# VectorE's own ordering in two edge passes of a graph network: drains in place of semaphores

## The edit

In both edge passes VectorE's waits for its own semaphores are taken out, and a `drain` of VectorE stands in their places, one ahead of each dependent instruction. The increments that served only these waits go; those that other engines await are made once per batch, and the thresholds are rescaled. The scan of the weights' sums (`zrun`) moves from behind step 0 to behind step 1 of the value chain. In the second pass a semaphore `carry_read` tells GpSimd that the first sum of a batch has read its predecessor.

```diff
             def fill(n, k, b):
-                dve.wait_ge(q_filled, n * B + b)
-                nc.vector.scalar_tensor_tensor(q_now[:, b, :], q_now[:, (b - 1) % B, :], keepb[k][:, b:b + 1],
-                                               qb[k][:, b, :], ALU.mult, ALU.add).then_inc(q_filled, 1)
+                done = nc.vector.scalar_tensor_tensor(q_now[:, b, :], q_now[:, (b - 1) % B, :], keepb[k][:, b:b + 1],
+                                                      qb[k][:, b, :], ALU.mult, ALU.add)
+                if b == B - 1:
+                    done.then_inc(q_filled, 1)
...
             def batch_b(i, first):
...
-                    dve.wait_ge(prod_s, n + 1)
+                    dve.drain()
                     nc.vector.tensor_reduce(score[:, :, 1:CW].rearrange("p h t -> p t h"),
...
+                    dve.drain()
+                    if not last:
                         fill(n + 1, other, 0)
-                    dve.wait_ge(scan_s, n * 4 + 1)
-                    dve.wait_ge(scan_s, n * 4 + 2)
...
-                    nc.vector.tensor_tensor_scan(run_max, penb[k][:, 0:NH * CW], flat, 0.0, ALU.add, ALU.max)\
-                        .then_inc(scan_s, 1)
+                    nc.vector.tensor_tensor_scan(run_max, penb[k][:, 0:NH * CW], flat, 0.0, ALU.add, ALU.max)
+                    dve.drain()
                     if not last:
                         fill(n + 1, other, 1)
-                    dve.wait_ge(scan_s, n * 4 + 3)
...
+                    dve.drain()
                     if not last:
                         fill(n + 1, other, 2)
-                    dve.wait_ge(scan_s, n * 4 + 4)
                     nc.vector.tensor_tensor(dif, score, top, ALU.subtract).then_inc(dif_s, 1)
                     for b in range(3, AHEAD):
                         if not last:
+                            dve.drain()
                             fill(n + 1, other, b)
...
-                    dve.wait_ge(carried_s, n + 1)
+                    dve.drain()
                     nc.vector.tensor_tensor(probs_h[:, :, 0], probs_h[:, :, 0],
...
-                    dve.wait_ge(weighed_s, n + 1)
...
                     for b in range(B):
                         if b:
-                            dve.wait_ge(state_s, n * B + b)
-                        nc.vector.scalar_tensor_tensor(st[:, b, :], st[:, b - 1, :] if b else carried,
-                                                       keepb[k][:, b:b + 1], weighed[:, b, :], ALU.mult, ALU.add)\
-                            .then_inc(state_s, 1)
-                        if b == 0:
-                            dve.wait_ge(zcarry_s, n + 1)
+                            dve.drain()
+                        done = nc.vector.scalar_tensor_tensor(st[:, b, :], st[:, b - 1, :] if b else carried,
+                                                              keepb[k][:, b:b + 1], weighed[:, b, :], ALU.mult, ALU.add)
+                        if b == B - 1:
+                            done.then_inc(state_s, 1)
+                        if b == 1:
...
             def batch_d(i, first):
...
                     for b in range(B):
-                        dve.wait_ge(sum_s, n * B + b + 1)
-                        before = rows[k][:, b - 1, :] if b else rows[1 - k][:, B - 1, :]
-                        nc.vector.scalar_tensor_tensor(rows[k][:, b, :], before, keepd[k][:, b:b + 1], rows[k][:, b, :],
-                                                       ALU.mult, ALU.add).then_inc(sum_s, 1)
+                        dve.drain()
+                        behind = rows[k][:, b - 1, :] if b else rows[1 - k][:, B - 1, :]
+                        done = nc.vector.scalar_tensor_tensor(rows[k][:, b, :], behind, keepd[k][:, b:b + 1],
+                                                              rows[k][:, b, :], ALU.mult, ALU.add)
+                        if b == 0:
+                            done.then_inc(carry_read, 1)
+                        if b == B - 1:
+                            done.then_inc(sum_s, 1)
```

More of the change, by code:

```diff
@@ L408, in build @@
         prod_s, dif_s = sem("prod_s"), sem("dif_s")
-        scan_s = sem("scan_s")
         probs_s, top_out = sem("probs_s"), sem("top_out")
-        zcarry_s, zrun_s, z_out = sem("zcarry_s"), sem("zrun_s"), sem("z_out")
-        weighed_s, carried_s = sem("weighed_s"), sem("carried_s")
+        zrun_s, z_out = sem("zrun_s"), sem("z_out")
+        weighed_s = sem("weighed_s")
         state_s = sem("state_s")
@@ L459, in build @@
         rows_in, sums_out = sem2("rows_in"), sem2("sums_out")
-        sum_s = sem("sum_s")
+        sum_s, carry_read = sem("sum_s"), sem("carry_read")
         carry1_ps, sameT_s, row1_io, row1_s = (sem(n) for n in ("carry1_ps", "sameT_s", "row1_io", "row1_s"))
@@ L543, in store_b @@
             def store_b(n, k):
-                sp.wait_ge(state_s, n * B + B)
+                sp.wait_ge(state_s, n + 1)
                 settle(sp)
@@ L555, in batch_b @@
                     if not last_batch(n):
-                        sp.wait_ge(q_filled, n * B + 1)
-                        settle(sp)
+                        if not (first and k == 0):
+                            sp.wait_ge(q_filled, n)
+                            settle(sp)
                         sp.dma_start(qb[1 - k], q_rows[:, bass.ds(n * B + B, B), :]).then_inc(q_in[1 - k], 16)
@@ L592, in batch_d @@
                     n = i * 2 + k
-                    sp.wait_ge(sum_s, n * B + B + 1)
+                    sp.wait_ge(sum_s, n + 2)
                     settle(sp)
@@ L913, in batch_d @@
                         if b == B - 1 and not (first and k == 0):
-                            pool.wait_ge(sum_s, (n - 1) * B + 2)
+                            pool.wait_ge(carry_read, n)
                             settle(pool)
@@ L1017, in batch_b @@
                     if not (first and k == 0):
-                        act.wait_ge(state_s, n * B)
+                        act.wait_ge(state_s, n)
                         settle(act)
@@ L1121, in batch_d @@
                     if not first:
-                        act.wait_ge(sum_s, (n - 1) * B + 1)
+                        act.wait_ge(sum_s, n)
                         settle(act)
@@ L1207, in _ @@
             pe.wait_ge(chunk_act, 2)
-            pe.wait_ge(state_s, STEPS)
+            pe.wait_ge(state_s, BATCHES)
             pe.wait_ge(z_out, BATCHES)
@@ L1274, in _ @@
             pe.wait_ge(sameT_s, 1)
-            pe.wait_ge(sum_s, STEPS + 1)
+            pe.wait_ge(sum_s, BATCHES + 1)
             nc.tensor.matmul(ps[:, 1, 0:HID], sameT, rows[LAST][:, B - 1, :], start=True, stop=True)\
@@ L1541, in _ @@
             dve.wait_ge(q_first_in, 16)
-            nc.vector.tensor_copy(q_now[:, 0, :], q_first[:]).then_inc(q_filled, 1)
+            nc.vector.tensor_copy(q_now[:, 0, :], q_first[:])
             for b in range(1, B):
+                dve.drain()
                 fill(0, 0, b)
+            dve.drain()
             chunked = [0]
@@ L1577, in products @@
                 dve.wait_ge(kv_in[k], arrived)
-                dve.wait_ge(q_filled, n * B + b1)
                 keys = kvb[k][:, b0:b1, 0:HID]
@@ L1587, in _ @@
             AHEAD = 5
-            nc.vector.tensor_copy(score[:, :, 0], top[:, :, B]).then_inc(scan_s, 1)
+            nc.vector.tensor_copy(score[:, :, 0], top[:, :, B])
             def batch_b(i, first):
@@ L1595, in batch_b @@
                     st = stb[k][:, :, 0:HID]
-                    dve.wait_ge(prod_s, n + 1)
+                    dve.drain()
                     nc.vector.tensor_reduce(score[:, :, 1:CW].rearrange("p h t -> p t h"),
-                                            kvb[k][:, :, 0:HID].rearrange("p b (h d) -> p b h d", d=HD), AX.X, ALU.add)\
-                        .then_inc(scan_s, 1)
+                                            kvb[k][:, :, 0:HID].rearrange("p b (h d) -> p b h d", d=HD), AX.X, ALU.add)
                     last = last_batch(n)
@@ L1622, in batch_b @@
                                                  penb[k][:, 1:NH * CW + 1][:, ::-1], run_max[:, ::-1], 0.0,
-                                                 ALU.add, ALU.max).then_inc(scan_s, 1)
+                                                 ALU.add, ALU.max)
+                    dve.drain()
                     if not last:
                         fill(n + 1, other, 2)
-                    dve.wait_ge(scan_s, n * 4 + 4)
                     nc.vector.tensor_tensor(dif, score, top, ALU.subtract).then_inc(dif_s, 1)
@@ L1635, in batch_b @@
                                             stb[other][:, B - 1, 0:HID].rearrange("p (h d) -> p h d", d=HD),
-                                            spread(probs_h[:, :, 0], HD), ALU.mult).then_inc(carried_s, 1)
+                                            spread(probs_h[:, :, 0], HD), ALU.mult)
                     nc.vector.tensor_tensor(weighed.rearrange("p b (h d) -> p b h d", d=HD),
@@ L1640, in batch_b @@
```

(8 more changed lines are left out.)

## The program it belongs to

```python
# layer 0, edges plus one self loop for each node
e = jnp.sum(q[d_all] * k[s_all], axis=-1) / np.sqrt(HD)
m = jax.lax.stop_gradient(jax.ops.segment_max(e, d_all, num_segments=n))
p = jnp.exp(e - m[d_all])
z = jax.ops.segment_sum(p, d_all, num_segments=n)
agg = jax.ops.segment_sum((p / z[d_all])[:, :, None] * v[s_all], d_all, num_segments=n)
...
# layer 1
neigh = jax.ops.segment_sum(feat[src], dst, num_segments=feat.shape[0])
h = (1.0 + eps[0]) * feat + neigh
```

## Where the time went without the edit

| | before |
|---|---|
| time, median of 3 runs | 4883.47 us (4878.78 to 4883.74) |
| the profiled execution's time, its span | 4884.08 us, 4882.5 us |
| GpSimd (POOL) busy | 3446.2 us, 71% |
| VectorE (DVE) busy | 2739.6 us, 56% |
| ScalarE (ACT) busy | 531.9 us, 11% |
| TensorE (PE) busy | 494.0 us, 10% |
| VectorE busy between 330 and 2300 us (first edge pass within) | 1588.33 of 1970 us |
| VectorE busy between 2850 and 4800 us (second edge pass) | 545.49 of 1950 us |
| chain that ended last, largest engine shares | POOL 39%, issue 20%, DMA 19%, DVE 17% |

### Its profile

One profiled execution on the slowest core, in us unless ns is written; L12 is line 12 of the kernel. 1 busy time (PEld: TensorE's weight loads), 2 busy tenths in 40 slices (PEclk: granted clock), 3 DMA queues, 4 the chain that ended last, 5 costly groups with the idle time before them and its releaser, 6 DMA issues.

```text
span 4882.5 us, 24339 instructions
## 1 busy us (share of the span) xinstructions
PE 494.0 (10%) x2321; PEld 356.8 (7%) x2321; DVE 2739.6 (56%) x7628; ACT 531.9 (11%) x1453; POOL 3446.2 (71%) x3609
## 2 busy tenths in 40 slices
PE   4620000000000000000288100000000000000005
PEld 2410000000000000000166100000000000000003
DVE  7837888888888888888688222222222222222224
ACT  3410000000000000000166100000000000000001
POOL 4677777777777777777554577777777777777766
PEclk8665555555555555555599655555555555555558
DMA  9995666666666666666332233333333333333334
GB/s 347 382 374 192 213 213 213 213 215 213 213 213 213 213 213 215 213 213 213 121 85 80 78 103 103 103 103 104 103 103 103 103 103 103 104 103 103 103 98 136
DMA packets 233365, 810.28 MB, mean 166 GB/s; under 512 B 66752, under 2 KB 93408, under 8 KB 183102
## 3 DMA queue, kind: packets, MB, share of 16 engines
q1 hardware_dynamic: 79484, 463.98, 25.1%
q0 software_dynamic: 139072, 331.82, 23.9%
q10 hardware_dynamic: 14722, 13.70, 0.8%
HBM read 455.06 MB, written 354.21 MB: 166 GB/s over the span
## 4 chain that ended last, share of the span: by engine, by line
POOL 39%; issue 20%; DMA 19%; DVE 17%; PE 4%; ACT 1%; SPq 0%; POOLq 0%; DVEq 0%; ACTq 0%
POOL arena L627 38%; DVE arena L1808 8%; DMA q_edges<-arena 6%; DMA arena<-h_tab,idx 5%; DMA arena<-kv_tab,idx 4%; DVE ps L1598 2%; DMA states<-arena 2%; DVE arena L1651 2%; PE ps L1230 2%; DVE arena L1580 1%; PE ps L1241 1%; DVE ps L1637 1%; DMA arena<-states,node_idx 1%; DVE ps L1535 1%; DVE arena L1716 1%
## 5 line engine op out<-in xcount | busy, mean ns | idle before, releaser
L627 POOL DMA_INDIRECT arena<-h_tab,idx x1568 | 1490.1, 950 | 530.6 <-issue 475.8
L627 POOL DMA_INDIRECT arena<-kv_tab,idx x1568 | 1481.6, 945 | 504.3 <-issue 478.1
L1808 DVE SCALAR_TENSOR_TENSOR arena<-arena 128x128 f32<-128x128 f32 x1568 | 554.4, 354 | 1445.4 <-DMA arena<-h_tab,idx 1393.2
L1535 DVE SCALAR_TENSOR_TENSOR ps<-ps,arena 128x128 f32<-128x128 f32 x1567 | 543.9, 347 | 4.0
L1651 DVE SCALAR_TENSOR_TENSOR arena<-arena,ps 128x128 f32<-128x128 f32 x1568 | 528.4, 337 | 0.5
L1580 DVE TENSOR_TENSOR arena<-arena,ps 128x512 f32<-128x512 f32 x392 | 266.2, 680 | 323.3 <-DMA arena<-kv_tab,idx 323.3
L627 POOL DMA_INDIRECT arena<-states,node_idx x196 | 193.2, 986 | 150.0 <-DVE node_idx L1751 89.8
L1124 ACT COPY arena<-keep 128x16 f32 (+1 forms) x98 | 19.8, 203 | 1933.2 <-DVE arena L1808 1930.1
L1637 DVE TENSOR_TENSOR ps<-arena,ps 128x2048 f32<-128x2048 f32 x98 | 224.2, 2288 | 0.0
L1598 DVE TENSOR_REDUCE ps<-arena 128x128 f32<-128x2048 f32 x98 | 223.4, 2280 | 0.0
L1200 PE MATMUL ps<-arena,ones 128*128 128x512 f32 x4 | 3.7, 1077 | 2050.3 <-DVE arena L1557 2050.3
(11 more groups left out here) (228 smaller groups left out, 1840.0 us busy)
## 6 DMA issues: line engine op xcount, KB each, us to landing
states<-arena SPq DMA_DIRECT2D x98, 1152.0 KB, 4.9
q_edges<-arena SPq DMA_DIRECT2D x98, 1024.0 KB, 6.0
arena<-q_edges SPq DMA_DIRECT2D x98, 1024.0 KB, 7.5
states<-arena SPq DMA_DIRECT2D x98, 1024.0 KB, 4.1
arena<-kv_tab,idx POOLq DMA_INDIRECT x1568, 2.9
arena<-h_tab,idx POOLq DMA_INDIRECT x1568, 2.6
kv_tab<-arena ACTq DMA_DIRECT2D x14, 896.0 KB, 9.5
arena<-kv_tab SPq DMA_DIRECT2D x14, 448.0 KB, 4.6
```

The costliest lines, as they stand in the source:

```text
L627: pool.indirect_dma_start(to, None, tab, bass.IndirectOffsetOnAxis(ap=at, axis=0)).then_inc(done, 16)
L1535: nc.vector.scalar_tensor_tensor(q_now[:, b, :], q_now[:, (b - 1) % B, :], keepb[k][:, b:b + 1], qb[k][:, b, :], ALU.mult, ALU.add).then_i ...
L1808: nc.vector.scalar_tensor_tensor(rows[k][:, b, :], before, keepd[k][:, b:b + 1], rows[k][:, b, :], ALU.mult, ALU.add).then_inc(sum_s, 1)
```

## Timing with the edit

Run time went up by 0.73%.

The changed kernel takes 4917.92 us (4914.13 to 4918.9), the kernel before 4882.24 us in the same comparison: a ratio of 1.0073, 95% interval 1.0062 to 1.0084, or 36 us more. The profiled execution's span went from 4882.5 to 4916.3 us.

A forecast was written before the change was run, and what follows sets the result against it. The prediction took GpSimd's gathers to bound both edge passes: 22 drains at 0.13 us add 2.9 us a batch, inside VectorE's 3.3 us wait, so only 2 to 3 us at the pass ends show: 4886 us, between 4877 and 4935.

The forecast's parts named there:

- GpSimd's gathers pace both passes and VectorE has room: Both edge passes: 16 gathers make a 20 us batch; VectorE waits 3.3 us a batch in the first, 13.82 in the second.
- a drain loses the overlap with an independent neighbour: First pass: a drain ahead of a step also waits for the fill, losing about 0.09 us at some 22 drains a batch.
- a drain by itself costs 0.04 us: First pass: a drain's own cost, estimated from a semaphore-ordered dependent pair at 0.39 us pitch where one takes 0.35.
- the likeliest case: First pass: drains add 2.9 us a batch, just inside the 3.3 us wait; gathers keep their pace, 4886 us.
- within 0.2%: Whole kernel: time changes by no more than 0.2% either way, chance 0.64.
- The other side: First pass: at 0.10 us a drain, batches grow 4.2 us and VectorE paces; 88 us added, 4970 us; slower by over 0.2%: 0.29.
- the last batches of the passes: Ends of both passes: VectorE finishes a last batch after the last gather, exposing some 2 to 3 us in all.
- the second pass takes its longer chain for nothing: Second pass: the chain is serial either way, 0.385 us a step, with room for twice that.

## Looking back

### Why the prediction was right in its mechanism and low in its time

The main cause: the 22 drains in a first-pass batch made VectorE's batch 3.68 us longer, from 16.78 to 20.46 us or 0.167 us a drain on average, while the gathers of the kernel before deliver a batch in 20.2 us on average. Up to the gathers' pace the growth was free. What went over it, 0.33 us a batch on average (1958.9 to 1991.1 us from the first to the last score reduction, 97 batches), is 32.2 us of the 33.8 us by which the span grew. Of these, 97 x 20.46 - 1958.9 = 25.7 us are the drains' longer batch; the other 6.5 us are short idle times of VectorE for which the profile names no releaser. Two runs show it from both sides. With semaphores put back at nine of the 22 places the kernel took 4881.12 us, not to be told from the 4876.61 us of the kernel before beside it. With all drains kept and two of four key products left out it took 4880.12 us.

That GpSimd's gathers pace both passes and VectorE has room: right, for the kernel before. The room was 3.3 us a batch in the first pass, and with the change VectorE's waits for landings there are gone (323.3 us before, 0.2 us after, ahead of the key products).

That a drain loses the overlap with an independent neighbour, 0.09 us at each of 22 places: right, but for the one place between two fills, which depend on each other in either form and went from 0.74 to 0.79 us. Between a fill and the next step the start had been 0.09 us ahead of the fill's recorded end.

That a drain by itself costs 0.04 us, as a self-awaited semaphore does: wrong, and this is the term that failed. A step behind a drain starts 0.08 us after the recorded end of the instruction before it, twice the estimate. It was taken from a pair ordered by semaphores, since no row of the kernel before held a drain. The sum should have been 22 x (0.09 + 0.08) = 3.7 us and not 2.9 us, and 3.7 us is over the 3.3 us of room, by 0.4 us a batch or 39 us in 98 batches. So the likeliest case was put just on the wrong side of the edge: 4886 us were forecast, 4917.92 us measured, and "within 0.2%" got a chance of 0.64 where the time grew by 0.73%, a case that got 0.29. The range of 4877 to 4935 held it because it reached past that edge, not because the sum did. The other side was named with the right mechanism, a drain of 0.10 us for 88 us more; the measured 0.08 us lies between the two.

That the last batches of the passes, which no later gather hides, add 2 to 3 us: not seen. Behind the last score reduction of the first pass the profiled executions took 2518.6 us before and 2517.8 us with the change.

That the second pass takes its longer chain for nothing: right. With that pass changed alone the batch of 16 sums went from 6.16 to 6.75 us and the kernel took 4877.18 us beside 4876.61 us, ratio 1.0000 (0.9991 to 1.0010).

The Trainium skill, in "VectorE: DVE Perf Modes", section "The DRAIN you can't avoid", says that the next VectorE instruction does not start until the pipe is empty, and also that an instruction that is not held starts earlier. This case's trace agrees with the second half for a step behind an independent fill, ordered by semaphores: it starts 0.09 us ahead of the fill's recorded end. An explicit drain there gives up that overlap and costs 0.17 us in all. The same section of the Trainium skill says that in its measurement a semaphore behind each instruction cost nothing extra. No run here leaves out both the semaphores and the drains, so none shows that.

### What to carry to other kernels

Where two independent chains are interleaved to hide each other's latency, semaphores keep the overlap and drains undo it: here a step started 0.09 us ahead of its neighbour's end with a semaphore, and 0.08 us behind it with a drain. When a change lengthens an engine that is not the bottleneck, compare the added time with that engine's wait per batch. If an error in one term, times its count, can carry the sum over that wait, as 0.04 us at 22 places did here, give the costly side its full weight. The same replacement in a pass with 13 us of wait per batch cost nothing.

### What the runs showed of the hardware that was not expected

A drain with nothing left to wait for still costs 0.05 us on VectorE (a second drain at all 22 places made a batch 21.52 us long in place of 20.46 us), and the first one puts the next instruction's start 0.08 us behind the recorded end of the one before it. A dependent pair of fills, serial in either form, went from 0.74 to 0.79 us: for a plain chain, too, the drain is the dearer ordering, by 0.04 to 0.05 us a link (16 sums of the second pass: 6.16 to 6.75 us, 0.59 us / 15 = 0.039 us).

The kernel after also shows idle time of VectorE in the first pass for which the profile names no releaser, such as this step behind the last key product of a batch:

```profile
1289.64 0.35 DVE L1649 SCALAR_TENSOR_TENSOR arena<-arena,ps 128x128 f32<-128x128 f32 x1 [0.44 <-issue]
```

It adds up to 7.8 us ahead of the value steps and fills (5.7 and 2.1 us), about the difference between a clean batch of 20.46 us and the average of 20.53 us. The DMA queue for instructions moved more in the same run, 102 packets against 79, and with every drain of the first pass doubled both rose again, to 119 packets and 16.1 us ahead of first-pass instructions. Whether the one follows from the other was not tried.
